# Five 16-head attentions: a batch's exponentials directly behind its scores in ScalarE's order

### What does this kernel compute?

```python
scores = jnp.einsum('bhqd,bhkd->bhqk', qh, kh) * inv_sqrt_d
scores = jnp.where(causal, scores, jnp.finfo(scores.dtype).min)
attn = jax.nn.softmax(scores, axis=-1)
out = jnp.einsum('bhqk,bhkd->bhqd', attn, vh)
out = out.transpose(0, 2, 1, 3).reshape(b, sq, H)
return out @ Wout.T
...
x = _layernorm(x + _L0_xattn_ref(x, ctx_512, ...), axis=-1)   # part 1; 10 is alike
x = _layernorm(x + _L1_attn_ref(x, ...), axis=-1)             # part 3, two key heads, rotary
x = _layernorm(x + _L2_attn_ref(x, ...), axis=-1)             # part 6
x = _layernorm(x + _L3_attn_ref(x, ...), axis=-1)             # part 9, rotary, 60 keys kept, "special"
```

### What does the change do?

In the turns 0 to 7 the exponentials of batch t are put between the scores of batch t and the early steps of turn t. They are left out where they stood, in turn t+1 ahead of the scores of t+1. Of the engines only ScalarE has a part in the step, so the orders of the others are as they were.

```diff
         side = [("proj", c.o, m, 0) for m in range(4)]
+        ahead = set()
         for t, steps in pipeline(("scores", "exps", "shares", "turn", "values"), c):
+            steps = [s for s in steps if s not in ahead]
             if c.special:
                 yield from steps
             else:
                 yield from (s for s in steps if s[0] in ("values", "shares"))
                 yield from (s for s in steps if s[0] not in ("values", "shares"))
-            if t < len(early):
+            if t < len(early) and early[t]:
+                if t < NB:
+                    ahead.add(("exps", c, t))
+                    yield "exps", c, t
                 yield from early[t]
             if t >= NB and side:
                 yield side.pop(0)
```

### What does the profiler show before the change?

One profiled execution on the slowest core, in us unless ns is written; L12 is line 12 of the kernel. 1 busy time (PEld: TensorE's weight loads), 2 busy tenths in 40 slices (PEclk: granted clock), 3 DMA queues, 4 the chain that ended last, 5 costly groups with the idle time before them and its releaser, 6 DMA issues.

```text
span 2945.8 us, 37472 instructions
## 1 busy us (share of the span) xinstructions
PE 2797.9 (95%) x14392; PEld 1755.0 (60%) x14392; DVE 1534.7 (52%) x2911; ACT 1036.6 (35%) x3000; POOL 684.2 (23%) x668
## 2 busy tenths in 40 slices
PE   8999989999999999999899899999999988999998
PEld 4555555555666565588655455555554555777766
DVE  4546565774755556501356766676546767111115
ACT  2320362211733333322163223233215463444441
POOL 0051022510300000034022221120000031777760
PEclk9999999999899999999999999999999998999999
DMA  4110121100011010377300000101000102896557
GB/s 179 43 58 22 58 72 58 52 18 1 25 41 51 36 54 29 110 269 257 103 19 24 27 24 27 36 18 58 29 22 30 55 23 76 302 331 202 189 171 185
DMA packets 66678, 249.11 MB, mean 85 GB/s; under 512 B 26554, under 2 KB 28602, under 8 KB 53764
## 3 DMA queue, kind: packets, MB, share of 16 engines
q1 hardware_dynamic: 31776, 177.88, 17.8%
q0 software_dynamic: 31344, 65.30, 6.6%
q10 hardware_dynamic: 3380, 3.53, 0.4%
HBM read 274.53 MB, written 42.13 MB: 107 GB/s over the span
## 4 chain that ended last, share of the span: by engine, by line
PE 74%; DVE 13%; ACT 7%; DMA 3%; issue 1%; POOL 1%; SPq 0%; ACTq 0%; POOLq 0%; DVEq 0%
PE P L1078 20%; PE P L1082 11%; PE P L1507 10%; PE P L1193 4%; PE P L1088 4%; PE P L1393 4%; ACT A L1668 4%; PE P L1375 4%; PE P L1153 3%; PE P L1154 3%; DMA W<-outputs 1%; PE P L1090 1%; PE P L1366 1%; DVE A L2254 1%; DVE A L2252 1%
## 5 line engine op out<-in xcount | busy, mean ns | idle before, releaser
L1567 ACT ACTIVATE A<-P 128x400 f32<-128x400 f32 (+5 forms) x585 | 302.5, 532 | 564.0 <-PE P L1393 170.8
L1078 PE MATMUL P<-X,W 128*128 128x400 f32 x816 | 307.3, 514 | 11.3 <-DMA W<-weights 8.5
L1078 PE MATMUL P<-A,W 128*128 128x400 f32 x840 | 309.8, 505 | 5.4 <-DVE A L2178 2.9
L2530 DVE TENSOR_TENSOR A<-P,A 128x128 f32<-128x128 f32 (+1 forms) x141 | 44.8, 318 | 458.4 <-ACT A L1834 458.4
L1078 PEld LDWEIGHTS P<-X,W 128*128 128x128 f32 x816 | 155.5, 194 | 130.1 <-issue 17.6
L1078 PEld LDWEIGHTS P<-A,W 128*128 128x128 f32 x840 | 158.2, 192 | 125.0 <-issue 6.6
L1668 ACT ACTIVATE A<-A,small 100x100 f32<-100x100 f32 (+1 forms) x640 | 227.5, 366 | 2.2 <-DVE small L2113 2.2
L1088 PE MATMUL P<-C,A 128*128 128x128 f32 (+5 forms) x1511 | 209.3, 261 | 19.9 <-POOL A L2591 6.0
L2591 POOL TENSOR_TENSOR A<-A,small 100x1600 f32<-100x1600 f32 x32 | 91.6, 2864 | 569.9 <-DVE small L2118 569.9
L1088 PEld LDWEIGHTS P<-C,A 128*128 128x128 f32 (+5 forms) x1511 | 168.0, 141 | 69.8 <-issue 37.4
L1745 ACT ACTIVATE A<-P,small 100x361 f32<-100x361 f32 x256 | 142.8, 562 | 140.6 <-DVE small L2263 140.6
(11 more groups left out here) (367 smaller groups left out, 4995.2 us busy)
## 6 DMA issues: line engine op xcount, KB each, us to landing
W<-weights SPq DMA_DIRECT2D x60, 1024.0 KB, 4.8
A<-experts SPq DMA_DIRECT2D x16, 1536.0 KB, 7.0
W<-experts SPq DMA_DIRECT2D x28, 768.0 KB, 4.9
KT<-experts SPq DMA_DIRECT2D x15, 768.0 KB, 6.1
W<-weights SPq DMA_DIRECT2D x17, 640.0 KB, 3.9
A<-experts SPq DMA_DIRECT2D x14, 768.0 KB, 5.6
A<-outputs SPq DMA_DIRECT2D x12, 768.0 KB
W<-outputs SPq DMA_DIRECT2D x8, 768.0 KB
```

The lines of the kernel that those rows point to most:

```text
L1078: self.e.matmul(out, a, b, start=i == 0, stop=False)
L1567: self.e.activation(out, in_, ACT.Copy).then_inc(*self.of(*item))
```

### How long did it take before?

| | |
|---|---|
| time, median of 3 | 2948.06 us (2947.09 to 2950.59) |
| profiled execution | 2947.58 us, span 2945.8 us, mean granted clock 0.976 |
| PE busy | 2797.9 us (95%) |
| DVE busy | 1534.7 us (52%) |
| ACT busy | 1036.6 us (35%) |
| POOL busy | 684.2 us (23%) |
| chain that ended last | PE 74%; DVE 13%; ACT 7%; DMA 3%; issue 1%; POOL 1% |
| L1668, exponentials | 640 ACTIVATE, 227.5 us busy |

### What was predicted before the run?

In the L2 attention TensorE, never idle, set the pattern; late turns would become a loop through ScalarE's V copy. Attention terms sum to +43, tails leave about +37 us: 2985 us, range 2955 to 3010.

### Did it help?

New time over old: 1.0328, so slower.

| | before | after |
|---|---|---|
| time, median of 8 | 2949.86 us | 3045.54 us (3040.6 to 3050.86) |
| ratio, 95% interval | | 1.0328 [1.0317, 1.034] |
| span of the profiled execution | 2945.8 us | 3043.2 us |
| mean granted clock | 0.976 | 0.958 |

The kernel got 95.7 us slower, 2.6 times the 37 us forecast. The work is the same: as many instructions on each engine, and VectorE, ScalarE and GpSimd busy for as long as before. From the two pages: the busy times of the changed kernel, and the line of the exponentials, changed and before (after the bar: busy us, mean ns of one, ScalarE's idle us just before them and what ended it).

A forecast was written before the change was run, and what follows sets the result against it.

The forecast's parts named there:

- The direction: Whole kernel: the change makes it slower, chance 0.88; within 0.2% 0.05, faster 0.07.
- the loop: L2 attention, three late turns: scores, maximum, exponentials, ScalarE's V copy, next scores; 11.3 us or more against 7.0, +13.
- the early turns cover it: L2 attention, early turns: they hold two projections more, which hide the loop, so no loss there.
- Earlier last exponentials give a little back in the tails: Ends of three attentions: some 2 us gained in each, taking the sum from +43 to about +37.
- The cross attentions: Both cross attentions: VectorE empties every other V, so some three turns each are lengthened, +12 each.
- The scores' wait for ScalarE's copies: Each cross attention: on the faster side (chance 0.07), TensorE's 6.9 us wait goes; with shorter L1, near 2930 us.
- The L1 attention: VectorE empties V, only early turns couple, and the first exponentials start earlier: about +2.
- The L3 attention: The attention with 60 keys: +4, given without further working.

### Why was the prediction wrong?

The direction and the loop were right; the size was less than half: +37 us forecast, +95.7 measured (2949.86 to 3045.54 us, ratio 1.0328), and outside the range of 2955 to 3010.

**The main cause.** ScalarE took its work in the order of the list. The changed order puts its copies of a turn's projections out of PSUM behind exponentials that can't start before VectorE has the maximum of the same turn's scores: in a late turn of the L2 attention a finished V projection lay 4.93 us in its bank until the last exponential was done. TensorE's next scores need those banks, and everything becomes one loop: scores, masks and maximum, 16 exponentials, copy, scores. With the exponentials still in their own turn, but behind the turn's projections, the kernel took 2985.8 us instead of 3045.5: 60 of the 96 us are this order. The greatest piece is V's copy: with V moved out by VectorE, and the changed order kept, the kernel took 3004.0 us, 41.5 us less, while the same edit to the kernel before changed nothing in all (2949.4 us; 6.5 us less in the cross attentions and the L2 attention together, 5.7 more in the L3 attention). With key and query projections ahead of the exponentials and V's alone behind them it took 3020.2 us, so that V's place alone is worth 34 us, and theirs 25.

**Point by point.**

- The loop in the late turns of the L2 attention was forecast at 11.3 us or more against 7.0. Measured: 11.68 to 12.40. That step held, and so did "the early turns cover it" (9.90 and 9.89 us as before in turns 0 and 1, 1.1 and 0.1 more in the next two). The loop was some 0.7 us longer than forecast, partly because TensorE's granted clock fell to 0.93 in this stretch after waits: the score matmuls took 1.28 to 1.67 us instead of 0.96. With idle matmuls in the waits, at a granted clock of 1.00, the loop was 11.53.
- "Earlier last exponentials give a little back in the tails" (some 2 us in each of three attentions) failed. From the start of the last scores to the end of the part, the time grew by 1.7 us in the L2 attention, 3.4 and 3.3 in the cross attentions and 1.6 in the L1 and L3 attentions. In the tail of the first cross attention the granted clock was 0.91 instead of 1.00, and the values matmuls waited 3.1 us for a copy of ScalarE.
- The cross attentions were put at +12 each; they lost 22.6 and 19.5. In the first of them the late turns behind a V of ScalarE's were +4.6 and +5.0, two earlier ones +1.8 and +1.7. Missed was the start: from the second scores to the third 4.02 us became 10.09, because the copies of the first turn's key projection and V stood behind the first exponentials, and TensorE's next V projection needed such a bank (4.89 us of wait). The scores' wait for ScalarE's copies, 6.9 us before, which was to go if the kernel got faster, grew to 12.0 us there.
- The L1 attention, put at +2 because VectorE empties its V: +9.4. One interval between scores grew from 9.19 to 13.77 us, and the values matmuls, which had never waited for ScalarE in this part, waited 3.7 us for its copies. Keeping key and query projections ahead of the exponentials took 3.8 us of the part back.
- The L3 attention was the worst: +4 forecast, without a working, +29.1 measured. The only copy that the forecast followed to its bank was V's. But the part's rotary matmuls read projections that ScalarE copies in the same turn, so they waited for the exponentials (14.3 us in four waits); with these projections ahead of the exponentials the part took 164.8 instead of 184.4 us. And ScalarE copies the values product in this part alone, whose bank is the fourth scores bank of the same turn. With the exponentials behind the turn's projections the late scores of the part still waited 15.3 us for such copies; with this one moved out by VectorE besides they did not wait for ScalarE, and the part went from 172.7 to 153.9 us.
- A second coupling was not forecast at all: the exponentials also stand ahead of ScalarE's next copies of values and transposes. With that as the only change of order the kernel was 38 us slower than before (2985.8 against 2947.5 us, timed beside it); with the L3 attention's values product on VectorE besides it was 16 us slower (2964.0 against 2947.9). These 16 go with waits of the values matmuls for ScalarE's copies of transposes, 25 us in the four other attentions where there were none before; that the one is the cause of the other was not tried by itself.

The failed step was therefore the count of what waits behind the exponentials: one copy per turn (V) was followed to its bank, and the others (projections that rotary steps read, values, transposes, the first turns) were not. The idea that a pure wait for a fresh maximum is the cost falls too, for the L2 attention: with all V on VectorE the L2 attention took 134.4 us against 133.5 before, with its exponentials waiting for the same turn's maximum as in the changed kernel (142.3 us of such waits in the whole kernel, 163.3 in the changed one).

### What carries over to other kernels?

Before moving a long step up in an engine that works in order, list every short step of that engine that it now stands ahead of, and follow each to who waits for it: the bank it empties, and the step that reads what it writes. If the long step itself waits for something of the same turn, each of these closes a loop through all engines, and its length, not anyone's busy time, sets the turn. Copies that empty PSUM belong ahead of long work, or on another engine; and a step that costs nothing one turn late should stay a turn late.

### What did the runs show of the hardware that was not expected?

TensorE's clock made the same work take longer once there were waits: the same 14392 instructions took 2835.9 us busy instead of 2797.9, and in the first cross attention's scores the granted clock fell from 0.93 to 0.80, the engine having waited between bursts. Windows of that stretch, before and after:

```profile
342.00:390.00 48.00, 40.86 (x486) 26.12 (x486) 39.68 (x70) 41.01 (x206) 14.32 (x5) 0.93 0.01 2
```
```profile
342.00:410.00 68.00, 47.09 (x486) 29.59 (x486) 41.76 (x72) 46.87 (x239) 17.17 (x6) 0.80 0.01 1
```

The same 486 instructions are 6.2 us longer busy. Little of this reached the time where it was tried: idle matmuls in the late waits of four of the attentions raised the clock (in this stretch from 0.80 to 0.87) and left the kernel at 3042.4 us against 3045.5. The filling takes time itself, so the clock's whole share stays open.
